# Last head pair with its query blocks in reverse, and the output projection and first feed-forward work placed between its steps

### What is the reference?

```python
x  = layernorm(x + attention(x))       # 16 heads of 64, causal, 4096 tokens, width 1024
x  = layernorm(x + ffn(x))

def ffn(x):
    h = layernorm(x, ln1_w, ln1_b)
    h = bitlinear(h, w1, b1)           # 1024 -> 4096
    h = gelu(h)
    h = layernorm(h, ln2_w, ln2_b)
    return bitlinear(h, w2, b2)        # 4096 -> 1024

def bitlinear(x, w, b):
    # x rounded to 8 bits with one scale per token, w to -1, 0, 1 with one scale per matrix
    return quant(x) @ ternary(w).T + b
```

### What was edited?

It does seven things. The last pair takes its query blocks in the order 3, 2, 1, 0. One K tile and three Q tiles of that pair move from the pair before into its first block. O tiles follow the new block order, three or four matmuls per step. At a block's start the first product with the values is put off by one step, so that it stands after the next scores. x1 takes the place of the attention output, tile by tile, and GpSimd writes it instead of VectorE; four residual buffers go round, and the copies of the ternary weights are issued one by one behind residual loads. The first norm of feed-forward tile 0 and its transposition (P) run between steps, and its f1 products stand between the last O tiles. In the feed-forward loop the output of tile t-1 is written after the first sum of tile t+1, and ScalarE writes the zeros that VectorE wrote in the last pair.

```diff
+def block(p, j):
+    return NQB - 1 - j if p == NP - 1 else j
+
-STEPS = [(p, qb, kb) for p in range(NP) for qb in range(NQB) for kb in range(8 * (qb + 1))]
+STEPS = [(p, block(p, j), kb) for p in range(NP) for j in range(NQB) for kb in range(8 * (block(p, j) + 1))]
+BLOCK = [4 * p + block(p, qb) for p, qb, kb in STEPS]
+ORD = [4 * block(NP - 1, t // 4) + t % 4 for t in range(NTIL)]
...
+    if p == NP - 1:
+        return [("K", 7, 7), ("Q", 7, 2), ("Q", 7, 1), ("Q", 7, 0)]
...
-                elif p == NP - 1:
-                    want = 3 if qb > 0 else 0
+                elif p == NP - 1 and j > 0:
+                    want = 3 if j == 1 or (j == 2 and k < 2) else 4
...
                             todo += [("O", t, nn) for t in range(4 * q, 4 * q + 4) for nn in range(2)]
+                            if q == 1:
+                                todo[2:2] = [("P", 0, 0), ("P", 0, 1)]
...
     # sync engine: loads
-            for k in range(4):
-                e.dma_start(w1s[:, k * 8192:(k + 1) * 8192], wsp_d[0, :, k * 8192:(k + 1) * 8192]).then_inc(sem["d_w1"], 16)
...
             e.wait_ge(sem["s_pe"], 7 * 80)
-            for t in range(3):
+            for t in range(4):
                 residual(t)
...
+            e.wait_ge(sem["fl_pe"], AT["Q", 7, 0] + 1)
+            ffn_weights(0)
+            ffn_weights(1)
+            for t in range(4, NTIL):
+                e.wait_ge(sem["x1_pool"], t - 3)
                 residual(t)
+                if t < 10:
+                    ffn_weights(t - 2)
...
     # GpSimd: x1
+            def first_norm(t):
+                k = n_rs
+                e.wait_ge(sem["ve_dve"], k + 1)
+                if t > 0:
+                    e.wait_ge(sem["x1_pool"], t)
+                e.tensor_scalar(col(NEG), col(MV + 2 * (k % 8)), -1.0, None, ALU.mult).then_inc(sem["pself"], 1)
+                power()
+                e.wait_ge(sem["pself"], t + 1)
+                e.wait_ge(sem["rs_pool"], k + 1)
+                e.tensor_scalar(x1_ap(t), xr[t % 4][:, :], col(NEG), col(RS + k % 8), ALU.add,
+                                ALU.mult).then_inc(sem["x1_pool"], 1)
...
             for t in range(NTIL):
+                first_norm(t)
+                if t in (2, 13):
+                    power()
+                if t + 4 < NTIL:
+                    out_bias(t + 4)
+                if t == 9:
                     e.wait_ge(sem["av_pe"], NSTEP)
...
     # tensor engine
                 for _ in range(PARTS[g]):
                     next(work)
+                if STEPS[g][2] == 0 and g > 0:
+                    continue
+                if STEPS[g][2] == 1 and g > 1:
+                    values(g - 1)
                 values(g)
...
+            for i in range(4):
+                f1(0, i)
+                for n in AFTER[i]:
+                    for _ in range(REST[n]):
+                        next(work)
             for _ in work:
                 pass
-            for t in range(2):
-                t1(t, 0)
-                t1(t, 1)
-                if t == 0:
-                    for i in range(4):
-                        f1(0, i)
...
     # scalar engine
+                if half(g) and STEPS[g][0] == NP - 1:
+                    i = e.activation(bass.AP(ptb, (g % 3) * 1024 + noff(g) - 64, [[3 * 1024, 128], [512, 2], [1, 64]]),
+                                     bass.AP(st, ZERO, [[64, 128], [0, 2], [0, 64]]), AF.Identity, bias=0.0, scale=1.0)
+                i.then_inc(sem["e_act"], 1)
+                if g == NSTEP - 2:
+                    e.wait_ge(sem["av_pe"], NSTEP - 8)
+                    e.dma_start(b1r[:, :], bass.AP(b1_d, 0, [[0, 128], [1, HID]])).then_inc(sem["d_b1"], 16)
...
     # vector engine, feed-forward loop
+                    if t == 0:
+                        start = second(0)
+                        next(start)
+                        next(start)
                     for i in range(4):
                         sums(t + 1, i)
+                        if i == 0 and t > 0:
+                            output(t - 1)
...
-                output(t)
+                if t + 2 >= NTIL:
+                    output(t)
```

More of the change, by code:

```diff
@@ L67, in tiles_of @@
             out = [("W", 0, 0)] + out
-    if p + 1 < NP:
+    if p + 1 == NP - 1:
+        out += [("K", p, 7), ("Q", p, 3)]
+        out += [("K", p + 1, 0), ("Q", p + 1, 3)] + [("K", p + 1, tg) for tg in range(1, 7)]
+    else:
         for qb in range(NQB):
             out += [("K", p + 1, 2 * qb), ("K", p + 1, 2 * qb + 1), ("Q", p + 1, qb)]
+    if p + 2 == NP - 1:
+        out = out[:-2]
     return out
+UNITS = {"K": 8, "V": 8, "Q": 8, "O": 8, "T": 1, "W": 1, "P": 1}
 def order_of_tiles():
@@ L83, in order_of_tiles @@
         todo = tiles_of(p)
-        for qb in range(NQB):
+        for j in range(NQB):
+            qb = block(p, j)
             n = 8 * (qb + 1)
@@ L89, in order_of_tiles @@
                 steps_left = n - 2
-            elif p == NP - 1:
-                share, steps_left = None, n
             else:
                 share = None
-                steps_left = sum(8 * (x + 1) for x in range(qb, NQB)) - 3
+                steps_left = n - 2 if p == NP - 1 else sum(8 * (x + 1) for x in range(qb, NQB)) - 3
             for k in range(n):
@@ L99, in order_of_tiles @@
                     share -= want
-                elif p == NP - 1:
-                    want = 3 if qb > 0 else 0
+                elif p == NP - 1 and j > 0:
+                    want = 3 if j == 1 or (j == 2 and k < 2) else 4
                 else:
-                    units = left + sum(size[x[0]] for x in todo)
+                    units = left + sum(UNITS[x[0]] for x in todo)
                     want = -(-units // max(1, steps_left))
-                    if k == 0:
+                    if k == 0 and p < NP - 1:
                         want += 2
@@ L127, in order_of_tiles @@
                 g += 1
-            turn.append((g + 2, p, qb))
+            turn.append((g + 2, p, j))
         assert p == NP - 1 or (not todo and left == 0), (p, len(todo), left)
     tail = [("T",) + x[1:] for x in turn] + todo
[L132 to L135, removed]
+    tail += [("O", t, nn) for t in range(12, 16) for nn in range(2)] + [("P", 1, 0), ("P", 1, 1)]
+    rest = ([left] if left else []) + [UNITS[x[0]] for x in tail]
+    return first, order + tail, parts, ready, rest
 FIRST, TILES, PARTS, READY, REST = order_of_tiles()
 NTILES = len(TILES)
-AT = {x: n for n, x in enumerate(TILES)}
+PLACE = {x: n for n, x in enumerate(TILES)}
+AT = {x: n for n, x in enumerate(x for x in TILES if x[0] != "P")}
+NSUM = len(AT)
+AFTER = (range(0), range(0, 3), range(3, 6), range(6, len(REST)))
 NW = 64
@@ L228, in build_program @@
     w2s = at("w2s", [128, HC * E], F8, rA + 32768)
[L229 to L232, removed]
+    b1r = at("b1r", [128, HID], F32, rV + NKB * VC * 2)
+    ln2w = at("ln2w_s", [128, HID], BF16, rV)
+    ln2b = at("ln2b_s", [128, HID], BF16, rV + NKB * VC * 2 + 16384)
+    xr = [at(f"xr{i}", [128, E], F32, o) for i, o in enumerate((rK, rK + 4096, rQ, rG + 24576))]
+    wo23 = at("wo23", [128, 2 * E], BF16, rG + 8192)
+    q1T0 = at("q1T0", [128, E], BF16, rG + 12288)
     hp = at("hp", [128, 2 * 1024], F32, rK + 8192)
     q1T = at("q1T", [128, 2 * E], BF16, rQ + 4096)
[L235 to L239, removed]
+    gt = [at(f"gt{i}", [128, HID], BF16, rG + 8192 * i) for i in range(2)]
+    q2 = [at(f"q2{i}", [128, HID], F16, rG + 8192 * i) for i in range(2)]
+    q2b = [at(f"q2b{i}", [128, HID], BF16, rG + 8192 * i) for i in range(2)]
+    q2T = at("q2T", [128, HID], BF16, rG + 16384)
+    x1b = at("x1b", [128, E], F32, rG + 24576)
     sqj = [at(f"sqj{i}", [128, E], BF16, rK + 8192 + 4096 * i) for i in range(2)]
@@ L242, in build_program @@
     ln1b = at("ln1b_s", [128, E], BF16, rP + 2048)
[L243 to L248, removed]
+    af = at("af", [128, E], BF16, rG + 28672)
+    q1 = at("q1", [128, E], F16, rG + 28672)
+    x1s = at("x1s", [128, NTIL * E], BF16, rT)
+    obr = at("obr", [128, E], F32, rG + 16384)
+    ln1w0 = at("ln1w0", [128, E], BF16, rG + 20480)
+    ln1b0 = at("ln1b0", [128, E], BF16, rG + 22528)
     b2r = at("b2r", [128, E], F32, rW)
@@ L419, in _ @@
                     clear(g)
-            e.wait_ge(sem["fl_pe"], AT["Q", 7, 3] + 1)
-            wo_load(2, 2)
+            e.wait_ge(sem["bg_dve"], 2 * NW + 1)
+            e.dma_start(bass.AP(wo23, 0, [[2 * E, 128], [E, 2], [1, E]]),
+                        bass.AP(wo_d, 2 * 128 * E, [[E, 128], [128 * E, 2], [1, E]])).then_inc(sem["d_wo2"], 16)
+            for k in range(4):
+                e.wait_ge(sem[f"d_sp{k}"], 16 * 16)
+            for d, r in ((ln1w_d, ln1w0), (ln1b_d, ln1b0)):
+                e.dma_start(r[:, :], bass.AP(d, 0, [[0, 128], [1, E]])).then_inc(sem["d_l1"], 16)
             n_rs = 0
@@ L497, in tiles @@
                     bank = pf[n % 2]
-                    if n >= 2:
-                        e.wait_ge(sem["fe_dve"], n - 1)
```

(128 more changed lines are left out.)

161 lines of the change are left out of this document (52 added, 109 removed).

### What did one profiled run look like?

The page is one execution under the profiler, slowest core; times in us unless marked ns, Lnnn a source line. Parts: engine busy times, 40 slices in busy tenths (PEclk is TensorE's granted clock), DMA queues, the critical chain, the costliest instruction groups (busy, mean ns, idle before and its releaser), DMA issues.

```text
span 1397.0 us, 29799 instructions; the slowest of 8 cores (1388.3 to 1397.0 us)
## 1 busy us (share of the span) xinstructions
PE 1240.2 (89%) x9988; PEld 610.6 (44%) x9988; DVE 832.5 (60%) x1173; ACT 832.5 (60%) x1058; POOL 172.2 (12%) x276
## 2 busy tenths in 40 slices
PE   4899999999999999999978956679999999999984
PEld 1444455555555555555534422234444444444431
DVE  1322246666656565655625436677878888887862
ACT  0245667878778787878845621366655556665542
POOL 3000000000000000000023321011111112111111
PEclk9999999999999999999969987889999999999997
DMA  9910236857636346455582172022221122222212
GB/s 143 167 56 4 43 98 177 243 153 224 167 109 167 96 129 164 135 147 152 143 281 63 60 145 66 0 46 49 72 47 46 46 46 55 51 59 63 46 46 61
DMA packets 106814, 142.04 MB, mean 102 GB/s; under 512 B 72368, under 2 KB 80560, under 8 KB 104240
## 3 DMA queue, kind: packets, MB, share of 16 engines
q1 hardware_dynamic: 101856, 118.62, 30.0%
q0 software_dynamic: 4672, 19.40, 8.8%
q10 hardware_dynamic: 144, 2.10, 0.5%
HBM read 125.94 MB, written 16.78 MB: 102 GB/s over the span
## 4 chain that ended last, share of the span: by engine, by line
PE 60%; DVE 16%; issue 9%; ACT 6%; DMA 6%; POOL 1%; DVEq 0%; SPq 0%; POOLq 0%; ACTq 0%
PE pf L518 14%; PE psS L574 11%; PE psA L600 8%; PE pf L531 8%; PE psS L652 8%; PE psA L670 7%; DMA xr<-xq 4%; DVE absp L988 3%; PE pf L557 3%; ACT gt L741 2%; DMA xT<-xt 2%; DVE gt L983 2%; ACT sqj L748 2%; DVE gt L985 2%; DVE hp L956 2%
## 5 line engine op out<-in xcount | busy, mean ns | idle before, releaser
L705 ACT ACTIVATE ptb<-psS 128x1024 bf16<-128x1024 f32 (+7 forms) x640 | 546.3, 875 | 227.2 <-PE psS L574 107.9
L600 PEld LDWEIGHTS psA<-vv,ptb 128*128 128x128 bf16 x4352 | 216.3, 99 | 153.7 <-issue 42.4
L652 PE MATMUL psS<-w1s,q1T 128*128 128x512 fp8e4 x1024 | 238.9, 394 | 28.4 <-DVE hp L956 25.6
L518 PE MATMUL pf<-xT,wkq_s 128*128 128x512 bf16 x768 | 239.9, 393 | 22.7 <-POOL st L387 13.4
L600 PE MATMUL psA<-vv,ptb 128*128 128x65 bf16 x4352 | 241.9, 195 | 14.9 <-DVE ptb L899 7.7
L670 PE MATMUL psA<-w2s,q2T 128*128 128x512 fp8e4 x1024 | 229.4, 383 | 27.8 <-DMA q2T<-q2b 27.8
L574 PE MATMUL psS<-qT,kT 64*128 64x512 bf16 (+7 forms) x1280 | 229.7, 354 | 15.4 <-ACT ptb L705 11.8
L652 PEld LDWEIGHTS psS<-w1s,q1T 128*128 128x128 bf16 x1024 | 102.4, 101 | 162.0 <-issue 52.5
L670 PEld LDWEIGHTS psA<-w2s,q2T 128*128 128x128 bf16 x1024 | 100.2, 99 | 148.5 <-issue 33.4
L727 ACT ACTIVATE q<-gt,absp 128x1024 f16<-128x1024 bf16 x64 | 71.1, 1137 | 122.5 <-DVE absp L994 122.5
L531 PE MATMUL pf<-wv_s,xT 128*128 128x512 bf16 x512 | 138.1, 387 | 6.3 <-DVE vv L842 3.6
(11 more groups left out here) (87 smaller groups left out, 1019.6 us busy)
## 6 DMA issues: line engine op xcount, KB each, us to landing
stage<-w1t SPq DMA_DIRECT2D x64, 512.0 KB, 4.9
stage<-w2t SPq DMA_DIRECT2D x64, 512.0 KB, 5.2
wspill<-tern SPq DMA_DIRECT2D x64, 128.0 KB, 2.1
xr<-xq SPq DMA_DIRECT2D x16, 512.0 KB, 3.8
out<-xr SPq DMA_DIRECT2D x16, 512.0 KB, 3.0
xT<-xt POOLq DMA_DIRECT2D x7, 1024.0 KB, 42.1
w1s<-wspill SPq DMA_DIRECT2D x4, 1024.0 KB, 17.4
w2s<-wspill SPq DMA_DIRECT2D x4, 1024.0 KB, 30.5
```

What stands on the lines that cost most here:

```text
L518: i = e.matmul(bank[:, :], wkq[:, o:o + 128], x, start=(ec == 0), stop=(ec == EC - 1))
L600: i = e.matmul(psA[:, h * 512 + c * 65:h * 512 + (c + 1) * 65], ptb[:, po:po + 128], vv[:, vo + 65 * h:vo + 65 * (h + 1)], start=(kb == 0 ...
L652: r = e.matmul(psS[i % 2][:, nn * 512:(nn + 1) * 512], q1T[:, (t % 2) * E + k * 128:(t % 2) * E + (k + 1) * 128], w1s[:, c0:c0 + 512], sta ...
L705: e.activation(bass.AP(ptb, (g % 3) * 1024 + noff(g), [[3 * 1024, 128], [512, 2], [1, w]]), bass.AP(psS[g % 2], noff(g), [[1024, 128], [51 ...
```

### What were the times without the change?

| | before |
|---|---|
| median of 3 runs | 1399.37 us |
| profiled execution, its own time | 1398.61 us |
| span of the profiled core (the cores: 1388.3 to 1397.0) | 1397.0 us |
| TensorE matmul busy | 1240.2 us (89%) |
| VectorE busy | 832.5 us (60%) |
| ScalarE busy | 832.5 us (60%) |
| GpSimd busy | 172.2 us (12%) |
| DMA issue of a residual tile (xr<-xq), to landing | 3.8 us, median |
| output bias added to a residual tile on GpSimd (L434) | 2344 ns each |
| power of a variance on GpSimd (L429) | 562 ns each |
| scaling of a 128x1024 f32 tile on GpSimd (L464) | 1194 ns each |

### What happened to the run time?

New time over old: 0.9873, so faster.

The kernel after takes 1381.14 us, the median of 4 runs, against 1399.26 us before. The ratio is 0.9873, with a 95% interval of 0.986 to 0.9886: faster by 1.3%, some 18 us. The prediction was 1351 us, with a range of 1333 to 1371.

What follows compares the result with a forecast made beforehand. TensorE's idle time and low clock between 695 and 925 us were taken as the loss. Filling gaps gives 36 us, clock 9, moved output 3: 1399.4 - 36 - 9 - 3 = 1351 us, range 1333 to 1371.

Steps and rivals of the forecast that it cites:

- Where the time is lost: TensorE from 695 to 925 us: 63 of 230 us idle, and about 28 us more from the lower granted clock.
- the residual loop costs about 8 us: Residual loop: about 8 us of idle time remain, since one round is as long as a tile between steps.
- The tail before the first transposed block: Chain from last output tile to first transposed block: about 11 us longer than the first-layer sums covering it; this remains idle.
- Block ends: Ends of blocks in the stretch from 695 to 925 us: some 8 us of idle time should remain.
- The clock: TensorE, 695 to 925 us: with less idle time, a third of the 28 us clock loss returns, 9 us.
- The moved output: Steady feed-forward part: output behind the next sum may shorten the 25.6 us of waits for hp, by 3 us.
- The way to the other side: Residual loop stalls 16 tiles by 3 us, moved output delays 16 by 1; about 1412 us; slower by over 2%: 0.03.

### Why was the prediction wrong?

**Where the time is lost: right.** The prediction put the cost in TensorE's idle time between the start of the last head pair and the first second-layer product, and in a low clock. That stretch went from 223.0 to 213.2 us; the other 8 of the 18 us gained lie ahead of it, since four projection tiles moved out of the pair before and into this stretch. From the first second-layer product to the end the kernel takes 481.8 us before and 482.6 us after.

**The main cause of the gain.** The f1 products of the first feed-forward tile (its first-layer products) fill waits between the last output tiles. With them alone put back behind the last output tile, the kernel takes 1396.7 us (ratio 0.999 to the kernel before, interval 0.9979 to 1.0), against 1380 us (0.9873) for the whole change. So without this placement the rest of the change, the reversed blocks, the moved projection tiles and the end of the zero fills, brings nothing to the slowest core, and 4.5 us of 19.5 to the mean of the eight (1387.0 us, against 1391.5 before and 1372.0 after): attention ends earlier, and the output tiles then stand waiting for their residuals, 35.1 us on core 5. Whether the placement would bring as much with the blocks in the old order was not run.

**The step that failed: "the residual loop costs about 8 us".** The prediction let 27 of 63 us of idle time stand, 8 of them for the loop of load, bias and scaling on GpSimd. Measured, 54.5 us stand (63.4 before), and the wait of output tiles for the residual sum alone is 24.7 us, more than the 22.0 us before. The price of a round was nearly right: 7.9 us by its terms, and 8.5 us from one bias to the next in the trace, of which 4 us are the load. What it was set against was not: the prediction called a round as long as a tile between steps, but seven of the 16 output tiles stand behind the last step, and there a tile takes TensorE 3.4 us (from 816.00 to 819.45 us in the kernel after), so the loop falls behind. Three things made up the missing gain:

1. *The parameter loads were left where they hurt.* The four loads of norm parameters go out between two residual loads, and GpSimd waits 14.56 us for the next residual tile where its neighbours take about 4. The kernel before has the same wait, of 16.00 us, with the same four loads just ahead of it; the prediction took the waits of that kernel as gaps to be filled, and did not ask which of their causes the change leaves. With the loads issued two tiles later, and nothing else changed, the kernel takes 1367.7 us, 12 us less (ratio 0.9785 against 0.9873). This is the largest single part of the missing gain. The Trainium skill, on the page "DMA: Bandwidth & Descriptors", section "Issuing engines are not separate DMA queues", says that DMAs started by different engines run on the same 16 DMA engines and interleave. The trace agrees: the residual load goes out from SyncE and the parameters from GpSimd, and 0.5 MB that otherwise takes about 4 us takes 14.35 us.
2. *A new wait in VectorE's order.* VectorE starts the first norm of feed-forward tile 1 among the output sums, and its step needs a power from GpSimd, which stands behind two residual rounds. VectorE is idle for 12.52 us with the next output sum behind it. Moving these steps behind the last output tile is worth 3.4 us alone (1376.2 us), and 4 us once the loads are moved too (ratio 0.9785 to 0.9756, 1367.7 to 1361.5 us). Both times the intervals overlap; the mean span of the eight cores falls by 6.1 us (1372.0 to 1365.9) and by 5.7 us (1361.6 to 1355.9), and the executions of the two kernels do not overlap in it (1368.5 at most against 1370.7 at least, and 1357.1 against 1361.3). The same form is seen once more at 753 us in the kernel after, where 5.05 us of VectorE's idle time end in a 5.84 us wait of TensorE for a block's normalization; that one was not undone.
3. *The load inside the round.* With both mended, adding the bias one tile later, so that the load runs during a round, gives another 7 us: 1355.7 us (ratio 0.9704, after 0.9756).

Together the three bring 24 us, and the time to 1355.7 us: the gaps can be filled, and the term for the residual loop was too small. That this comes near the predicted 1351 us is in part luck. With all three, core 5 is still idle for 34 us up to the first second-layer product, not 27, and the clock costs less than was forecast (below).

**The tail before the first transposed block: near.** It was put at 11 us above the products that cover it; from the last output tile on, TensorE is idle for 13.9 us, of which the wait for q2T (the transposed block) is 8.2 us, from 15.4, and 2.5 us are waits of tile 1's f1 products for VectorE.

**Block ends: mis-sized.** They were put at some 8 us. The waits for the normalized block and for its transposition are 5.8 and 5.9 us, and those for the exponentials, which had no term, 3.4 us: 15 us, of which the one of 5.8 us comes from the queue described under 2.

**The clock: a miss of 5 us, because the idle time stayed.** A third of 28 us was to come back, 9 us. Weighting busy time by granted clock in the four stretches, the loss is 159.62 - 132.96 = 26.7 us before and 158.73 - 135.97 = 22.8 us after: 4 us came back, and the granted clock from the end of attention to the last output tile was 0.80. In the run with all three repairs it was 1.00 there on core 5 (second row):

```profile
core 5: us, PE busy (x) PEld busy (x) DVE busy (x) ACT busy (x) POOL busy (x), PEclk, DMA share, GB/s
684.00:791.30 107.30, 95.01 (x967) 50.22 (x966) 41.45 (x77) 68.77 (x95) 42.03 (x36) 0.92 0.45 151
791.30:833.50 42.20, 37.42 (x175) 16.44 (x172) 28.38 (x53) 10.38 (x17) 26.48 (x30) 1.00 0.31 95
833.50:868.70 35.20, 18.03 (x73) 7.67 (x74) 28.73 (x41) 12.62 (x17) 7.86 (x8) 0.81 0.46 89
```

By these rows 184.7 - 150.5 = 34 us are idle and the clock costs 11 us, 16 less than before the change, where a third of 28 was forecast. On that run's slowest core, 2, it is 42 us of idle time and 16 us for the clock. Each long wait is followed by matmuls at the lower of the two levels: the group of 6 after 10.04 us of idle time takes 2.72 us, and the same group in steady work 1.46 us.

**The moved output: wrong.** It was counted at 3 us. With the output alone put back in its old place the kernel takes 1380.25 us (0.9868, against 0.9873). The wait for hp, 25.6 us before, is 31.6 us after, in more and shorter pieces (27 instead of 13), and the stretch from the first second-layer product to the end takes the same on all eight cores whether the output is moved (481.3 to 482.6 us) or not (481.6 to 483.0 us).

**The way to the other side** was the loop interfering with the weight copies and the parameter loads, for 48 us, and the moved output delaying TensorE, for 16 us (added to 1351 they give 1415 us, not 1412). Beside the 1 MB weight copies the rounds took 8.4 to 9.1 us, apart from one of 13.2 us that waited for VectorE's statistics; it was the parameter loads, which it also named, that stalled it, once and for 14.6 us rather than at each tile. The moved output delayed nothing.

### What carries over to other kernels?

Before a wait is counted as a gap that other work will fill, ask what ends it, and whether the change moves that: a load that is under way together with a bulk transfer is just as late afterwards, and work placed into the gap only hides it as long as the work lasts. When a step that waits for another engine is placed among steps that free buffers, look at what that other engine has to do first; the wait is not for one short operation, but for all that stands ahead of it. A loop that spans three engines is made shorter by taking the load's latency out of it, even at the price of one buffer less of lead (here 7 us of 1361).

### What did the runs show of the hardware?

A 0.5 MB load from SyncE's queue took 14.35 us with 2.5 MB of parameters from GpSimd's queue in flight, and 3.94 us one round earlier. Another 0.5 MB load from SyncE's queue, b2r, which landed in 3.8 us in the kernel after, took 9.2 and 12.6 us in the two runs in which the parameter loads had been moved beside it (the loads issued two tiles later, and all three repairs). During the stretch of 824 to 846 us all DMA together moved 142 GB/s, while short stretches elsewhere in that trace show over 250. The parameter loads repeat one row for 128 partitions, but that alone does not make a load slow: b2r does the same in 3.8 us, and 2 MB of b1r from ScalarE's queue did it in 11.3 us, where 1 MB of ln2w from GpSimd's took 11.4 us. Whether it is GpSimd's queue that makes the difference was not tested.

One VectorE operation that takes 0.81 us (the median of 32) took 2.54 us, at 874.35 in the kernel after, while GpSimd added a 128x1024 tile from 874.21 for 2.13 us. These are the two rows, from the timelines of VectorE and GpSimd:

```profile
874.35 2.54 DVE L1041 TENSOR_SCALAR gt<-gt,absp,st 128x2048 bf16<-128x2048 bf16 x1 [0.81 <-POOL st L462]
```

```profile
874.21 2.13 POOL L521 TENSOR_TENSOR x1b<-x1s,b2r 128x1024 f32<-128x1024 bf16 x1
```

The Trainium skill, on the page "SBUF — State Buffer", section "Who interferes with whom", describes one pair of ports that VectorE and GpSimd share, held by one of them for a whole instruction. The trace agrees in the main: the operation started 0.14 us after GpSimd's and ends 0.55 us after it, a little earlier than a full wait and its own 0.81 us would give. A second case ends just so: at 758.22 us a VectorE addition that takes 0.69 us elsewhere took 1.54 us beside a GpSimd bias of 2.35 us that had begun at 756.86. It was not tested by an experiment here.
